# Routed experts of a mixture in blocks of 256 rows, with fp32r passes over operands split on the chip

## The edit

The blocks become 256 rows (39 of them in place of 71). The three products of a block run as three fp32r passes with 256 moving columns. Each operand is split for that per block: ScalarE writes the rounded part, VectorE subtracts it for the rest; this is done to the rows, w1, w2, w3 and the gated hidden units. w3 no longer lies on the chip for all experts: the block's 512 KB come by DMA, two blocks ahead. TensorE's order is first(j), second(j), transposes of j+1, down(j-1). In the routing, blocks are counted in 256 rows, and the inverse list has 78 columns of 128 rows.

```diff
+BLOCK = 2 * P
-    NB, NC = 2 * T + E - 1, N // 512
+    NB, NC = 2 * N // BLOCK + E - 1, N // 512
+    HALFS = NB * BLOCK // P
...
-        w3 = sb("w3", [P, E, KH, D])
-        own_w1, own_w2 = sb("own_w1", [P, KD, H]), sb("own_w2", [P, KD, H])
-        xT = [sb(f"xT{s}", [P, KD, P]) for s in range(2)]
-        silu, gluT = sb("silu", [P, KH, P]), sb("gluT", [P, KH, P])
+        own_w1, own_w2 = [[sb(f"{n}_{p}", [P, KD, H], F32R) for p in range(2)] for n in ("own_w1", "own_w2")]
+        own_w3 = [sb(f"own_w3_{p}", [P, KH, D], F32R) for p in range(2)]
+        w3_f = [sb(f"w3_f{s}", [P, KH, D]) for s in range(2)]
+        xT = [sb(f"xT_{p}", [P, KD, R], F32R) for p in range(2)]
+        silu = sb("silu", [P, KH, R])
+        glu = [sb(f"glu_{p}", [P, KH, R], F32R) for p in range(2)]
...
+            def load_w3(s, j):            # SP, after keep(s, j - 2)
+                n = sp.value_load(block_e[0:1, bass.ds(j, 1)], min_val=0, max_val=E - 1)
+                if not isinstance(j, int) or j >= 2:
+                    sp.wait_ge(w3_ready, ONE + j - 1)
+                sp.dma_start(w3_f[s][:], ins["L0_ffn_rw3"][bass.ds(n, 1)].rearrange("e (k p) d -> p (e k) d", p=P)).then_inc(w3_in[s], 16)
...
+            def rest_of(j, n, w, own_w, hi, ready):          # VectorE
+                dve.wait_ge(hi, ONE + j + 1)
+                nc.vector.tensor_tensor(flat(own_w[1]), of(w, n), flat(own_w[0]).bitcast(F32), ALU.subtract).then_inc(ready, 1)
...
+            def step(s, j, used, first=False, last=False):
+                if not last:
+                    after = expert(j + 1)
+                    own(1 - s, j + 1, after)
+                    rest_of(j + 1, after, w1, own_w1, w1_hi, w1_ready)
+                gated(s, j, 0)
+                if not last:
+                    rest_of_rows(j + 1)
+                gated(s, j, 1)
+                if not last:
+                    rest_of(j + 1, after, w2, own_w2, w2_hi, w2_ready)
+                if not first:
+                    out_rows(1 - s, j - 1, expert(j - 1), used)
+                for h in range(2):
+                    rest_of_glu(j, h)
+                rest_of_w3(s, j)
...
+            def silus(s, j):                                 # ScalarE
+                act.wait_ge(own_ready, ONE + j + 1)
+                act.wait_ge(glu_lo, ONE + 2 * j)
...
+            def rounded_glu(j):
+                act.wait_ge(y_done, ONE + j)
...
+            def step(s, j, used, last=False):
+                silus(s, j)
+                if not last:
+                    after = expert(j + 1)
+                    rounded(j + 1, after, w1, own_w1, p1_done, w1_hi)
+                    rounded(j + 1, after, w2, own_w2, p2_done, w2_hi)
+                    rounded_rows(j + 1)
+                rounded_glu(j)
+                rounded_w3(s, j, used)
...
+            def hidden(j, w, bank, read, done):              # TensorE
+                for h in range(2):
+                    if not isinstance(j, int) or j > 0:
+                        pe.wait_ge(read, ONE + 2 * (j - 1) + h + 1)
+                    for m in range(HM):
+                        at = P * (HM * h + m)
+                        for k in range(KD):
+                            for a, b in PASSES:
+                                last = nc.tensor.matmul(bank[h][:, R * m:R * (m + 1)], w[a][:, k, at:at + P], xT[b][:, k, :],
+                                                        start=(k == 0 and a + b == 0), stop=(k == KD - 1 and a == 1))
+                    last.then_inc(done, 1)
...
             def down(j):
-                n = expert(j)
-                pe.wait_ge(glu_ready, ONE + j + 1)
+                pe.wait_ge(w3_ready, ONE + j + 1)
                 pe.wait_ge(y_ready, ONE + j)
+                for r in range(2):
+                    for m in range(KH):
+                        if m % HM == 0:
+                            pe.wait_ge(glu_lo, ONE + 2 * j + m // HM + 1)
+                        for a, b in PASSES:
+                            last = nc.tensor.matmul(b_y[:, D * r:D * (r + 1)], glu[a][:, m, P * r:P * (r + 1)], own_w3[b][:, m, :],
+                                                    start=(m == 0 and a + b == 0), stop=(m == KH - 1 and a == 1))
                 last.then_inc(y_done, 1)
...
-                    first(1 - h, j)
-                    rows_T(h, j + 1, i + 1)
-                    down(j - 1)
-                    second(1 - h, j)
+                    first(j)
+                    second(j)
+                    rows_T(h, j + 1, i + 1)
+                    down(j - 1)
```

More of the change, by code:

```diff
@@ L856, in shared_expert @@
             logits, block_e, block_f, source = route
-            E, NB = logits.shape[2], block_e.shape[1]
+            E, NB, HALFS = logits.shape[2], block_e.shape[1], source.shape[1]
             GROUPS, TG, HOT = 16, 4, 4
@@ L872, in shared_expert @@
             token = sb("token", [P, T])
-            positions, block_ids = sb("positions", [P, P], F16), sb("block_ids", [P, NB], F16)
+            positions, block_ids = sb("positions", [P, P], F16), sb("block_ids", [P, HALFS], F16)
             pos_hot = sb("pos_hot", [P, HOT, TG, P], F16)
-            blk_hot = sb("blk_hot", [P, HOT, TG, NB], F16)
+            blk_hot = sb("blk_hot", [P, HOT, TG, HALFS], F16)
             route_consts, const, route_step, shifted, exp_ready, mask_ready, sums_done, hot_ready, inverse_done = [sem(a) for a in (
@@ L1180, in inverse @@
                 for a in range(TG):
-                    last = nc.tensor.matmul(b_inverse[:, 0:NB], pos_hot[:, i % HOT, a], blk_hot[:, i % HOT, a],
+                    last = nc.tensor.matmul(b_inverse[:, 0:HALFS], pos_hot[:, i % HOT, a], blk_hot[:, i % HOT, a],
                                             start=(i == 0 and a == 0), stop=(i == GROUPS - 1 and a == TG - 1))
@@ L1210, in routed_blocks @@
     KH, NB = H // P, block_e.shape[1]
-    PAIRS = NB // 2
+    R = BLOCK
+    HM = KH // 2
+    LOOPS = (NB - 3) // 2
     with phase(nc) as (e, semaphore, begin):
@@ L1218, in routed_blocks @@
         b3 = sb("b3", [P, E, D])
-        own_w1, own_w2 = sb("own_w1", [P, KD, H]), sb("own_w2", [P, KD, H])
+        own_w1, own_w2 = [[sb(f"{n}_{p}", [P, KD, H], F32R) for p in range(2)] for n in ("own_w1", "own_w2")]
+        own_w3 = [sb(f"own_w3_{p}", [P, KH, D], F32R) for p in range(2)]
+        w3_f = [sb(f"w3_f{s}", [P, KH, D]) for s in range(2)]
         own_b = [sb(f"own_b{s}", [P, 2, KH]) for s in range(2)]
-        xb = [sb(f"xb{s}", [P, D]) for s in range(2)]
-        xT = [sb(f"xT{s}", [P, KD, P]) for s in range(2)]
@@ L1223, in routed_blocks @@
-        silu, gluT = sb("silu", [P, KH, P]), sb("gluT", [P, KH, P])
-        yb = [sb(f"yb{s}", [P, D]) for s in range(2)]
-        w_in, b_in, b3_in, b_done, b_ready = [sem(n) for n in ("w_in", "b_in", "b3_in", "b_done", "b_ready")]
-        shared_in = sem("shared_in")
-        xb_in, kept = g.pool_dma(2), [sem(f"kept{s}") for s in range(2)]
-        w1_ready, w2_ready = sem("w1_ready"), sem("w2_ready")
-        xT_done, xT_ready, own_ready, p1_done, p2_done = [sem(n) for n in (
-            "xT_done", "xT_ready", "own_ready", "p1_done", "p2_done")]
@@ L1231, in routed_blocks @@
-        silu_ready, glu_ready, y_done, y_ready = [sem(n) for n in ("silu_ready", "glu_ready", "y_done", "y_ready")]
-        b_x, b_p1, b_p2, b_y, b_b = g.bank[0:5]
+        xb = [sb(f"xb{s}", [P, 2, D]) for s in range(2)]
+        xT = [sb(f"xT_{p}", [P, KD, R], F32R) for p in range(2)]
+        silu = sb("silu", [P, KH, R])
+        glu = [sb(f"glu_{p}", [P, KH, R], F32R) for p in range(2)]
+        yb = [sb(f"yb{s}", [P, 2, D]) for s in range(2)]
+        b_in, b3_in, b_done, b_ready, shared_in = [sem(n) for n in ("b_in", "b3_in", "b_done", "b_ready", "shared_in")]
@@ new lines, in routed_blocks @@
+        w3_in = [sem(f"w3_in{s}") for s in range(2)]
+        xb_in, kept = g.pool_dma(2), [sem(f"kept{s}") for s in range(2)]
+        w1_hi, w2_hi, w3_hi, w1_ready, w2_ready, w3_ready = [sem(n) for n in (
+            "w1_hi", "w2_hi", "w3_hi", "w1_ready", "w2_ready", "w3_ready")]
+        xT_done, x_hi, x_ready, own_ready, p1_done, p2_done = [sem(n) for n in (
+            "xT_done", "x_hi", "x_ready", "own_ready", "p1_done", "p2_done")]
+        silu_ready, glu_ready, glu_hi, glu_lo, y_done, y_ready = [sem(n) for n in (
+            "silu_ready", "glu_ready", "glu_hi", "glu_lo", "y_done", "y_ready")]
@@ L1233, in routed_blocks @@
+        b_x, b_y, b_b = g.bank[0], g.bank[5], g.bank[6]
+        b_p1, b_p2 = g.bank[1:3], g.bank[3:5]
         block = begin()
+        flat = lambda a: a[:].rearrange("p a b -> p (a b)")
+        of = lambda w, n: w[:, bass.ds(n, 1)].rearrange("p o k h -> p (o k h)")
+        two = lambda h: slice(HM * h, HM * (h + 1))
         @block.sync
@@ L1238, in _ @@
                 sp.dma_start(b_rows[E * KH * k:E * KH * (k + 1)], b.rearrange("e (m p) -> (e m) p", p=P)).then_inc(b_in, 16)
```

(183 more changed lines are left out.)

15 lines of the change are left out of this document (6 added, 9 removed).

## The computation

```python
B, T, D, H = (4, 512, 256, 512)      # x here is (4, 1024, 256)
E, S, K = (8, 2, 2)
def _swiglu_stacked(x, w1, b1, w2, b2, w3, b3):
    p1 = jnp.einsum('btd,ndh->nbth', x, w1) + b1[:, None, None, :]
    p2 = jnp.einsum('btd,ndh->nbth', x, w2) + b2[:, None, None, :]
    glu = jax.nn.silu(p1) * p2
    return jnp.einsum('nbth,nhd->nbtd', glu, w3) + b3[:, None, None, :]
scores = jax.nn.softmax(x @ gate_w + gate_b, axis=-1)
weights, indices = jax.lax.top_k(scores, K)
routed_all = _swiglu_stacked(x, rw1, rb1, rw2, rb2, rw3, rb3)
gathered = jnp.take_along_axis(jnp.transpose(routed_all, (1, 2, 0, 3)), indices[..., None], axis=2)
routed = jnp.sum(weights[..., None] * gathered, axis=2)
shared = _swiglu_stacked(x, sw1, sb1, sw2, sb2, sw3, sb3).mean(axis=0)
return shared + routed
```

## Baseline

| what | value |
|---|---|
| time, median of 3 runs | 2387.49 us (2375.33 to 2391.52) |
| the profiled execution's own time | 2387.75 us |
| its span in the profile | 2386.0 us |
| PE, DVE, ACT busy over the span | 86%, 68%, 47% |
| rows of the routed stage's last store, first and last start | 669.4 us, 1055.0 us (71 blocks) |
| PE busy, 880 to 920 us | 40.00 of 40 us, granted clock 1.00 |
| DVE, ACT, POOL busy, 880 to 920 us | 20.92, 14.60, 6.61 us |
| DMA, 880 to 920 us | 0.15 of the engines, 49 GB/s |

### One profiled run, no edit

The page is one execution under the profiler, slowest core; times in us unless marked ns, Lnnn a source line. Parts: engine busy times, 40 slices in busy tenths (PEclk is TensorE's granted clock), DMA queues, the critical chain, the costliest instruction groups (busy, mean ns, idle before and its releaser), DMA issues. The chain is left out here.

```text
span 2386.0 us, 50458 instructions
## 1 busy us (share of the span) xinstructions
PE 2043.9 (86%) x18343; PEld 1381.4 (58%) x18344; DVE 1614.5 (68%) x2795; ACT 1121.8 (47%) x2161; POOL 441.0 (18%) x603
## 2 busy tenths in 40 slices
PE   5888888799899999989978899999999999971260
PEld 4667667468799999978867434334333343330150
DVE  5666666666545555546654689999999999657921
ACT  3545545333233333332223178888888888630010
POOL 1010010110011111123443111221222112200054
PEclk9999999899999999999989679999999999675595
DMA  2000000381241111123349689745845901020064
GB/s 89 2 0 0 0 0 0 109 307 54 68 149 46 47 48 48 48 61 106 106 149 283 157 73 70 55 43 50 56 45 45 72 20 30 25 71 0 1 187 130
DMA packets 205607, 170.07 MB, mean 71 GB/s; under 512 B 121324, under 2 KB 184392, under 8 KB 203304
## 3 DMA queue, kind: packets, MB, share of 16 engines
q1 hardware_dynamic: 186008, 129.54, 28.6%
q0 software_dynamic: 17744, 26.26, 4.2%
q10 hardware_dynamic: 1728, 12.58, 1.5%
HBM read 104.20 MB, written 63.84 MB: 70 GB/s over the span
## 5 line engine op out<-in xcount | busy, mean ns | idle before, releaser
L1956 ACT ACTIVATE ga_probT<-banks 128x512 f32<-128x512 f32 x1024 | 556.8, 597 | 171.9 <-PE banks L2016 123.9
L1913 DVE TENSOR_REDUCE ga_nmax<-banks 128x1 fp32r<-128x1024 f32 x512 | 610.4, 1219 | 26.1 <-PE banks L2003 24.9
L2003 PE MATMUL banks<-a_ks,a_qs 48*128 48x512 f32 x1024 | 389.9, 464 | 10.2 <-PEq L77 6.4
L2016 PE MATMUL banks<-a_qs,a_ks 49*128 49x512 f32 x1024 | 389.8, 461 | 2.3 <-ACT ga_probT L1956 2.3
L2033 PE MATMUL banks<-ga_probT,a_v 128*32 128x256 f32 x4096 | 341.7, 408 | 6.2 <-ACT ga_o L1962 6.2
L2003 PEld LDWEIGHTS banks<-a_ks,a_qs 48*128 48x128 f32 x1024 | 158.3, 194 | 224.7 <-DVE ga_nmax L1913 172.3
L1373 PEld LDWEIGHTS banks<-rb_xT,rb_own_w 128*128 128x128 f32 x2272 | 269.3, 194 | 7.2 <-issue 2.7
L1373 PE MATMUL banks<-rb_xT,rb_own_w 128*128 128x128 f32 x2272 | 270.0, 278 | 3.0 <-DMA rb_w<-in_L_ffn_rw_dram 2.5
L1879 POOL DMA_DIRECT2D a_qs<-ga_max_rows x256 | 130.8, 519 | 576.6 <-DVE ga_max_rows L1920 535.4
L2033 PEld LDWEIGHTS banks<-ga_probT,a_v 128*32 128x32 f32 x4096 | 82.8, 110 | 203.6 <-ACT ga_probT L1956 147.3
L1348 ACT ACTIVATE rb_silu<-banks,rb_own_b 128x128 f32<-128x128 f32 x284 | 80.9, 367 | 254.7 <-PE banks L1373 254.7
(11 more groups left out here) (323 smaller groups left out, 2996.6 us busy)
## 6 DMA issues: line engine op xcount, KB each, us to landing
m_xnT<-xnT_parts ACTq DMA_DIRECT2D x12, 1024.0 KB, 4.9
sorted_out<-rb_yb SPq DMA_DIRECT2D x71, 128.0 KB, 1.7
m_w<-in_L_ffn_rw_dram SPq DMA_DIRECT2D x2, 4096.0 KB
values<-pg_v SPq DMA_DIRECT2D x16, 512.0 KB, 3.2
a_v<-values SPq DMA_DIRECT2D x16, 512.0 KB, 8.5
a_qs<-queries_rounded SPq DMA_DIRECT2D x28, 256.0 KB, 8.9
a_ks<-keys_rounded SPq DMA_DIRECT2D x28, 256.0 KB, 9.7
xnT_parts<-np_parts SPq DMA_DIRECT2D x6, 1024.0 KB, 8.1
```

The source lines that it names most:

```text
L1913: nc.vector.tensor_reduce(nmax[b % 2][:, at:at + 1], slot[:], axis=AX.X, op=ALU.max, negate=True).then_inc(use_read, 1)
L1956: nc.scalar.activation(probT[k % SETS][2 * h + n][:], b_t[ring_place["weights", w] % RING][:], ACT.Exp, scale=SCALE).then_inc(exp_ready, 1)
L2003: return nc.tensor.matmul(slot[:, HALF * kh:HALF * (kh + 1)], qs[a][rows, n, P * q:P * (q + 1)], ks[a][rows, n, HALF * kh:HALF * (kh + 1)] ...
L2016: nc.tensor.matmul(bank[:], ks[a][rows, 2 * gp + n, P * kt:P * (kt + 1)], qs[a][rows, 2 * gp + n, HALF * hf:HALF * (hf + 1)], start=True, ...
```

## Forecast, written ahead of the run

It took TensorE and a loop over ScalarE and VectorE as limits, both about 9.7 us per block: stage 378 us, 14 us less, minus about 4 us at start and end, leaving about 10: 2378 us, range 2348 to 2406.

## On the chip

Change in run time: -1.5%.

The changed kernel takes 2350.89 us (median of 10 runs, 2340.32 to 2356.17) beside 2387.21 us before (10 runs): ratio 0.9846, 95% interval 0.9817 to 0.9875, 30 to 44 us less. The forecast of 2378 us had the direction and its range held the time, but its likeliest case, within 1%, was not what came.

A forecast was written before the change was run, and what follows sets the result against it.

The forecast's parts named there:

- likeliest case, within 1%: Whole kernel: time within 1% of before, chance 0.64; faster by over 1% had 0.22, slower by over 1% 0.14.
- TensorE bounds the stage before: Routed stage before: TensorE's products follow without a gap, 5.52 us per 128 rows, 392 us for 71 blocks.
- TensorE needs 9.75 us per 256 rows after: Routed stage after: 72 products at 125 ns, 9.0 us, plus 0.75 us of transposes; 39 blocks are 380 us.
- the gain that it gave TensorE alone, 12 us: Routed stage: TensorE's work alone gains only 12 us, 392 us before and 380 us after.
- A loop takes 9.7 us and becomes a second limit: Silu and rounding on ScalarE, then VectorE's work in order, make 9.5 us per block, 9.7 with hand-overs.
- Both limits are about equal: Routed stage after: TensorE and the loop both give about 9.7 us per block, 378 us, 14 us less.
- The loads of w3 hide: Loads of w3 in the routed stage have a whole block's time and should hide.
- Start and end lose about 4 us: Wait for w3 at the start goes; last block's rounding, subtracting and down are exposed: about 4 us net loss.

## Review

### Why the forecast had the direction and missed the size

**The main cause of the gain is the spacing of TensorE's instructions: with it, TensorE's own work for 256 rows falls from 11.04 to 8.92 us.** How near the changed kernel comes to that is set by a loop over ScalarE and VectorE, which holds each block at 9.10 us. By their starts in the traces, a plain fp32 product is two instructions, 0.112 us apart with 128 moving columns (32 in 3.57 us before) and 0.216 us with 256; an fp32r pass is one instruction, 0.1125 us with 128 columns and 0.118 with 256 (48 in 5.65 us, read in a kernel like the changed one but with two silu tiles in turn, where nothing holds TensorE up). For w1 and w2 the change doubles the moving columns. The product with w3 has 256 moving columns in either kernel: 8 instructions in 1.73 us per 128 rows before, 24 in 2.91 us per 256 rows in that kernel. One product with a 128 x 128 piece of w1 or w2, and TensorE's whole work (products and transposes, without its waits):

| form | one product of w1 or w2, us per 256 rows | TensorE's own work, us per 256 rows | measured period, us | steady part of the stage |
|---|---|---|---|---|
| before: fp32, twice 128 | 4 x 0.112 = 0.45 | 11.04 | 5.52 per 128 rows | 71 blocks, 391.9 us |
| fp32, 256 | 2 x 0.216 = 0.43 | 10.80 | 10.80 | 39 blocks, 421 us |
| passes, twice 128 | 6 x 0.1125 = 0.68 | 14.36 | 7.60 per 128 rows | 71 blocks, 540 us |
| changed: passes, 256 | 3 x 0.118 = 0.35 | 8.92 | 9.10 | 39 blocks, 354.9 us |

The row of the kernel before by which w3's spacing is read (the next block starts at 889.72 us):

```profile
887.99 1.89 PE L1395 MATMUL banks<-rb_w,rb_gluT 128*128 x8
```

Either half of the change alone loses. Blocks of 256 rows with plain fp32 took 2424.07 us: TensorE's work per row stays nearly what it was, and 39 x 256 rows are 10% more than 71 x 128. The passes in blocks of 128 rows took 2544.64 us: a pass costs nearly the same for half the columns, and TensorE waits another 0.42 us per block. Together they gain.

The Trainium skill's page "TensorE: Matmul & The Clock Gate" (LDWEIGHTS) gives the load of P weight columns as P / 1.2 ns, an estimate of 107 ns for 128, and (Back-to-back issue gap) says that the spacing is set by load and matmul together. The traces agree in kind: 112.5 ns with 128 columns, 118 with 256, for the same weights. The 81 ns that the Trainium skill gives there for 128 columns are not what these products took.

The forecast's steps, one by one:

- *TensorE bounds the stage before.* Right: 5.52 us per block without a gap.
- *TensorE needs 9.75 us per 256 rows after.* Too long by 0.83. With two silu tiles, so that the loop no longer holds it up, TensorE took 8.92 us. The forecast priced the 72 products at 125 ns, busy time by count from another stage, 9.0 us; their spacing here was 118 to 121 ns, 8.56 us. It priced the four transposes at 0.75 us from a merged length; from their start to that of the next products they take 0.36. So the gain that it gave TensorE alone, 12 us, was too small: 39 times 8.92 is 348 us, 44 less than before.
- *A loop takes 9.7 us and becomes a second limit: a block's silu on ScalarE waits for the rests of the last block's gated units, then w1 is rounded, then VectorE works in order up to the next such rests.* The mechanism was right, and it is what sets the pace: with the second pass of the product with w3 left out, TensorE's work was 0.9 us shorter per block and the output rows still took 341.9 us for 342.0; with two silu tiles, which cut the loop, they took 336.0. The size was off by 0.6 us: the loop takes 9.10. In the changed kernel's trace ScalarE's part with its hand-overs came out as summed, 2.77 us (888.68 to 891.45). VectorE's part was summed to 6.89 us from single durations and took 6.33 (891.45 to 897.78), because an instruction that waits for nothing starts about 0.09 us before the end of the one ahead: the subtraction of 1.22 us at 894.76 is followed at 895.89.
- *Both limits are about equal.* Right, 9.10 and 8.92.
- *The loads of w3 hide.* Right: 0.5 us of waiting in 280 us.
- *Start and end lose about 4 us: the wait for w3 at the start goes, the chain of the last block comes.* The 3.8 us measured agree by luck. Those two were there, 2.49 us gone and 3.44 us come, and from the first product to the last output rows either kernel takes 9.0 us more than its steady blocks. The 3.8 us lie where the forecast had no term, before the first product: the rows of a block of 256 arrive 2.5 us later after the write of the list by which they are gathered, and their transposes, rounding and rest take 1.3 us more than transposes and copy did before.

So the mechanism held, and the term that was mis-sized is the length of a block, 9.7 us by either limit where 9.10 were measured; 39 times the 0.6 us is 23 us, most of what lies between the 2378 us forecast and the 2350.89 measured. Both limits were too long, each for its own reason. The net gain was a small difference between two large sums, 391.9 and 354.9 us, so an error of 6% in one of them turned "within 1%" into 1.5% faster.

The Trainium skill's page "VectorE: DVE Perf Modes" (The TRN2 errata) gives an fp32 `tensor_tensor` as (N+151)/0.96 ns, 691 for 512 elements and, as an estimate, 1224 for 1024. The trace has 687 and 1221 as the mean length of one; in a row they come closer, two of 512 in 1.29 us.

What stays open: that the whole program's time follows the stage is seen to within the runs' spread only (33.2 us by the stage in two profiles, 30 to 44 by the runs). The two kernels with half of the change were run once each; their losses, 42 and 166 us, are far beyond that spread. With two silu tiles the stage is 6 us shorter in the trace, but in whole times that is inside the interval.

### What to carry to other kernels

Price a matmul by the distance between starts in a stretch where the engine has no gap, with the same weights and columns, and not by a merged length or by busy time over count. Where an instruction's cost hardly depends on the moving columns, as here between 128 and 256, more passes pay only together with more columns, so count both against the padding that they bring. When one engine's work shrinks, add up the longest chain through the others from start to start as well. Here it came out 0.18 us from TensorE's own time, and work on either alone bought 6 us of the stage or nothing. A full busy row did not tell which of them set the pace: TensorE was recorded busy for all of the 9.10 us of a block whose work it can do in 8.92.

### What the runs showed of the hardware

At a granted clock of 1.00, an fp32r pass with 128 moving columns started every 0.1125 us, one with 256 every 0.118 us, and an fp32 instruction went from 0.112 to 0.216 us: twice the columns cost the fp32 product nearly twice, the fp32r pass 5%. VectorE's instructions that waited for nothing overlapped the one ahead by about 0.09 us: the ten in the loop have mean durations that add up to 7.09 us and took 6.33, 0.76 us less over nine hand-overs. The forecast's sum was only 0.56 us too long, since it priced the gating of 256 columns at 0.42 us and here one took 0.477.
